# Routed experts in groups of two pairs: operations on 512 columns, six PSUM banks, the low halves on VectorE alone

## The edit

The 33 pairs become 17 groups of two pairs (the last has one), and silu, the two products, `mH` and `mL` work on both pairs of a group at once, 512 columns. `AB` holds three groups in six banks, and the routing's PSUM tiles lie inside `AB` and `DN`. `wH` and `wL` have four slots of two pairs. GpSimd's part goes; VectorE makes all low halves, one operation of 1536 columns for a group in the loop. The first high copy of the weights stands behind the second norm on ScalarE. In iteration g, ScalarE makes the two high copies of group g+3, and they wait for the slot's former group, that is for down(g-1). `wS` keeps 26 pairs, and the last seven are loaded over the first ones.

```diff
-    LOADS = [1, 1, 2, 4, 4] + [5] * 4 + [1]
-    GATES = [2, 4, 5, 11, 11]
+    NG = (NP + 1) // 2
+    members = lambda g: range(2 * g, min(2 * g + 2, NP))
+    LOADS = [1, 1, 2, 4, 4, 4, 5, 5, 6, 1]
+    GATES = [2, 4, 6, 10, 11]
-    RING, SLOTS, AHEAD, FRONT = 3, 6, 4, 4
+    RING, SLOTS, FRONT = 3, 4, 3
+    KEPT = sum(LOADS[:-2])
-        wS = sb("wS", [P, NP, W])
-        wH, wL = (sb(n, [P, SLOTS, W], F32R) for n in ("wH", "wL"))
+        wS = sb("wS", [P, KEPT, W])
+        wH, wL = (sb(n, [P, SLOTS, 2, W], F32R) for n in ("wH", "wL"))
-        AB = ctx.enter_context(nc.psum_tensor("e_AB", [P, RING, 2, OP], F32))
+        AB = ctx.enter_context(nc.psum_tensor("e_AB", [P, RING, 2, 2, OP], F32))
...
-            @block.gpsimd
-            def _(pool):
-                for e in range(FRONT):
-                    pool.wait_ge(s_wh, e + 1)
-                    pool.tensor_tensor(wL[:, e % SLOTS, :], wS[:, e, :], wH[:, e % SLOTS, :], ALU.subtract)\
-                        .then_inc(s_front, 1)
...                                       # TensorE
                 gate_up(0)
-                gate_up(1)
                 pe.wait_ge(s_comb, 1)
                 for s in range(OWN):
                     m = pe.transpose(GT[0:ROUTES, s * P:(s + 1) * P], comb[:, s, :], sh.ident[:])
                 m.then_inc(s_ct, 1)
-                for e in range(NP):
-                    if e + 2 < NP:
-                        gate_up(e + 2)
-                    down(e)
+                gate_up(1)
+                for g in range(NG):
+                    if g + 2 < NG:
+                        gate_up(g + 2)
+                    down(g)
...                                       # ScalarE
-                    if e >= SLOTS:
-                        act.wait_ge(s_dn, e - SLOTS + 1)
-                    act.copy(wH[:, e % SLOTS, :], wS[:, e, :]).then_inc(s_wh, 1)
+                    if e >= 2 * SLOTS:
+                        act.wait_ge(s_dn, e // 2 - SLOTS + 1)
+                    act.copy(wH[:, e // 2 % SLOTS, e % 2, :], wS[:, e % KEPT, :]).then_inc(s_wh, 1)
                 apply(0, lambda s: sh.y_own[:, s, :])
-                high_weights(0)
                 act.wait_ge(s_x, 1)
                 apply(1, lambda s: x[:, 1, s, :])
-                high_weights(1)
+                high_weights(0)
...
+                for g in range(NG):
+                    n = len(members(g))
+                    act.wait_ge(s_ab, g + 1)
+                    if g >= 2:
+                        act.wait_ge(s_mid, g - 1)
+                    act.activation(sg[:, g % 2, 0:n, :], AB[:, g % RING, 0:n, 0, :], ACT.Silu).then_inc(s_sg, 1)
+                    if g + FRONT < NG:
+                        for e in members(g + FRONT):
+                            high_weights(e)
+                    act.wait_ge(s_mid, g + 1)
+                    if g >= 2:
+                        act.wait_ge(s_dn, g - 1)
+                    act.copy(mH[:, g % 2, 0:n, :], mid[:, g % 2, 0:n, :]).then_inc(s_mh, 1)
...                                       # VectorE
+                def low_weights(g, b, n):
+                    dve.wait_ge(s_wh, 2 * g + b + n)
+                    if g >= SLOTS:
+                        dve.wait_ge(s_dn, g - SLOTS + 1)
+                    slot, e = slice(b, b + n), 2 * g + b
+                    return dve.tensor_tensor(wL[:, g % SLOTS, slot, :], wS[:, e % KEPT:e % KEPT + n, :],
+                                             wH[:, g % SLOTS, slot, :], ALU.subtract)
...
+                for g in range(NG):
+                    n = len(members(g))
...
+                    dve.wait_ge(s_ab, g + 1)
+                    dve.wait_ge(s_sg, g + 1)
+                    if g >= 2:
+                        dve.wait_ge(s_ml, g - 1)
+                        dve.wait_ge(s_mh, g - 1)
+                    dve.tensor_tensor(mid[:, g % 2, 0:n, :], AB[:, g % RING, 0:n, 1, :], gate[:, 2 * g:2 * g + n, :],
+                                      ALU.mult).then_inc(s_ug, 1)
+                    dve.wait_ge(s_ug, g + 1)
+                    dve.tensor_tensor(mid[:, g % 2, 0:n, :], sg[:, g % 2, 0:n, :], mid[:, g % 2, 0:n, :], ALU.mult)\
+                        .then_inc(s_mid, 1)
+                    if g + FRONT < NG:
+                        low_weights(g + FRONT, 0, len(members(g + FRONT))).then_inc(s_wl, 1)
+                    dve.wait_ge(s_mh, g + 1)
+                    dve.tensor_tensor(mL[:, g % 2, 0:n, :], mid[:, g % 2, 0:n, :], mH[:, g % 2, 0:n, :],
+                                      ALU.subtract).then_inc(s_ml, 1)
```

More of the change, by code:

```diff
@@ L1684, in own_experts @@
     GU, W = 2 * C * P, 2 * C * P + D
-    LOADS = [1, 1, 2, 4, 4] + [5] * 4 + [1]
-    GATES = [2, 4, 5, 11, 11]
+    NG = (NP + 1) // 2
+    members = lambda g: range(2 * g, min(2 * g + 2, NP))
+    LOADS = [1, 1, 2, 4, 4, 4, 5, 5, 6, 1]
+    GATES = [2, 4, 6, 10, 11]
     EARLY, AFTER = 5, [0, 0, 1, 1, 3]
     assert sum(LOADS) == sum(GATES) == NP and EARLY + sum(AFTER) == len(LOADS)
-    RING, SLOTS, AHEAD, FRONT = 3, 6, 4, 4
+    RING, SLOTS, FRONT = 3, 4, 3
+    KEPT = sum(LOADS[:-2])
+    assert KEPT % 2 == 0
     OP = OWN * P
@@ L1711, in own_experts @@
         gate = sb("gate", [P, NP, OP])
-        sg, ug, mid = (sb(n, [P, 2, OP]) for n in ("sg", "ug", "mid"))
-        mH, mL = (sb(n, [P, 2, OP], F32R) for n in ("mH", "mL"))
-        AB = ctx.enter_context(nc.psum_tensor("e_AB", [P, RING, 2, OP], F32))
+        sg, mid = (sb(n, [P, 2, 2, OP]) for n in ("sg", "mid"))
+        mH, mL = (sb(n, [P, 2, 2, OP], F32R) for n in ("mH", "mL"))
+        AB = ctx.enter_context(nc.psum_tensor("e_AB", [P, RING, 2, 2, OP], F32))
         DN = ctx.enter_context(nc.psum_tensor("e_DN", [P, OWN, TQ], F32))
-        TP = ctx.enter_context(nc.psum_tensor("e_TP", [P, C, OP], F32))
-        LG = ctx.enter_context(nc.psum_tensor("e_LG", [P, OWN, D], F32))
-        GT = ctx.enter_context(nc.psum_tensor("e_GT", [P, TQ], F32))
+        TP = AB[:, RING - 1, 0]
+        LG = AB[:, RING - 1, 1]
+        GT = DN[:, 0, 0:OP]
         s_load = [sem(f"load{i}") for i in range(len(LOADS))]
@@ L1726, in own_experts @@
         s_max, s_exp, s_link, s_comb, s_ct, s_gt = (sem(n) for n in ("max", "exp", "link", "comb", "ct", "gt"))
-        s_wh, s_front, s_wl, s_ab, s_sg, s_ug, s_mid, s_mh, s_ml, s_dn = (
-            sem(n) for n in ("wh", "front", "wl", "ab", "sg", "ug", "mid", "mh", "ml", "dn"))
+        s_wh, s_wl, s_ab, s_sg, s_ug, s_mid, s_mh, s_ml, s_dn = (
+            sem(n) for n in ("wh", "wl", "ab", "sg", "ug", "mid", "mh", "ml", "dn"))
         s_out = sh.stored
@@ L1743, in load @@
                     mine = slice(sum(LOADS[:n]), sum(LOADS[:n + 1]))
-                    sp.dma_start(wS[:, mine, :], weights[:, mine, :]).then_inc(s_load[n], 16)
+                    if mine.start == KEPT:
+                        sp.wait_ge(s_wl, (NP - KEPT + 1) // 2)
+                    home = slice(mine.start % KEPT, mine.start % KEPT + LOADS[n])
+                    sp.dma_start(wS[:, home, :], weights[:, mine, :]).then_inc(s_load[n], 16)
                 for n in range(EARLY):
@@ L1764, in _ @@
                 sp.wait_ge(s_out, 16)
-            @block.gpsimd
-            def _(pool):
-                for e in range(FRONT):
-                    pool.wait_ge(s_wh, e + 1)
-                    pool.tensor_tensor(wL[:, e % SLOTS, :], wS[:, e, :], wH[:, e % SLOTS, :], ALU.subtract)\
-                        .then_inc(s_front, 1)
             @block.tensor
             def _(pe):
[L1775 to L1790, removed]
-                    m.then_inc(s_ab, 1)
[L1793 to L1800, removed]
@@ new lines, in gate_up @@
+                def gate_up(g):
+                    pe.wait_ge(s_wh, members(g)[-1] + 1)
+                    pe.wait_ge(s_wl, g + 1)
+                    if g >= RING:
+                        pe.wait_ge(s_ug, g - RING + 1)
+                        pe.wait_ge(s_sg, g - RING + 1)
+                    for b in range(len(members(g))):
+                        cut = lambda t, i, c: t[:, g % SLOTS, b, (i * C + c) * P:(i * C + c + 1) * P]
+                        for i in (1, 0):
+                            k = 0
+                            for c in range(C):
+                                for u, v in split_passes(cut(wH, i, c), cut(wL, i, c), xH[:, c, :], xL[:, c, :]):
+                                    m = pe.matmul(AB[:, g % RING, b, i, :], u, v, start=(k == 0),
+                                                  stop=(k == 3 * C - 1))
+                                    k += 1
+                    m.then_inc(s_ab, 1)
@@ new lines, in down @@
+                def down(g):
+                    pe.wait_ge(s_ml, g + 1)
+                    for b, e in enumerate(members(g)):
+                        for s in range(OWN):
+                            qs = slice(s * P, (s + 1) * P)
+                            for k, (u, v) in enumerate(split_passes(mH[:, g % 2, b, qs], mL[:, g % 2, b, qs],
```

(31 more changed lines are left out.)

## The computation

```python
x = x + ln(attention_0(ln(x)));  x = x + ln(ffn_0(ln(x)))
x = x + ln(attention_1(ln(x)));  x = x + ln(experts(ln(x)))

def experts(h):                                   # h: tokens x 256
    shared = sigmoid(h @ sg.T) * ((silu(h @ wg.T) * (h @ wu.T)) @ wd.T)
    probs = softmax(h @ router.T)                 # 64 experts
    vals, idx = top_k(probs, 8)
    comb = scatter(vals / sum(vals), idx)         # tokens x 64
    out = 0
    for e in range(64):                           # inner width 64
        g, u = split(h @ gate_up[e].T)
        out += ((silu(g) * u) @ down[e].T) * comb[:, e]
    return out + shared
```

## Where the time went without the edit

| | |
|---|---|
| time, three executions | 1214.91, 1237.22 and 1290.88 us, median 1237.22 |
| profiled execution, span of its slowest core (core 1) | 1212.8 us (all cores 1201.3 to 1212.8) |
| expert stage on core 1 | about 1110.8 to 1212.8 us |
| first gate_up starts | 1123.0 us |
| TensorE idle before the gate_up of the third pair | 3.07 us, for GpSimd's `wL` |
| TensorE idle before the first down | 2.49 us |
| first down starts, last down ends | 1136.99 us, 1205.16 us |
| 1160 to 1203.5 us: TensorE, VectorE, ScalarE busy | 43.25, 40.58, 28.91 of 43.5 us |
| granted TensorE clock there | 1.00 |

### Profiler output for the unedited kernel

The page is one execution under the profiler, slowest core; times in us unless marked ns, Lnnn a source line. Parts: engine busy times, 40 slices in busy tenths (PEclk is TensorE's granted clock), DMA queues, the critical chain, the costliest instruction groups (busy, mean ns, idle before and its releaser), DMA issues. The chain is left out here.

```text
span 1212.7 us, 21303 instructions; the slowest of 8 cores (1201.3 to 1212.8 us)
## 1 busy us (share of the span) xinstructions
PE 1099.0 (91%) x7528; PEld 803.1 (66%) x7528; DVE 763.7 (63%) x1736; ACT 659.9 (54%) x1351; POOL 257.8 (21%) x375
## 2 busy tenths in 40 slices
PE   4988999999999999994999997899999999985797
PEld 4754444444444544433888887788888888874797
DVE  3488878888878788504445554655555555543597
ACT  4535667767676767643445642444443545343575
POOL 5011121212212212104212342412212231201100
PEclk9969999999999999956999998899999999997898
DMA  3131051322414040002001000101101100003770
GB/s 105 40 52 17 19 63 23 50 39 34 58 24 54 19 54 2 2 1 75 1 1 37 1 2 10 51 1 36 36 1 36 36 9 27 19 1 121 221 236 9
DMA packets 27267, 49.13 MB, mean 41 GB/s; under 512 B 4891, under 2 KB 20957, under 8 KB 25053
## 3 DMA queue, kind: packets, MB, share of 16 engines
q1 hardware_dynamic: 27165, 47.78, 18.1%
HBM read 34.59 MB, written 0.33 MB: 29 GB/s over the span
## 5 line engine op out<-in xcount | busy, mean ns | idle before, releaser
L784 DVE TENSOR_REDUCE x_own<-n_M 128x1 f32<-128x512 f32 (+3 forms) x640 | 345.7, 601 | 33.3 <-PE n_M L673 25.3
L699 PE MATMUL n_S<-queries,keys 64*128 64x512 f32 (+2 forms) x640 | 230.6, 444 | 10.4 <-ACT X L758 4.5
L673 PE MATMUL n_M<-keys,queries 62*128 62x512 f32 (+2 forms) x640 | 199.1, 425 | 9.1 <-PEq L343 2.3
L673 PEld LDWEIGHTS n_M<-keys,queries 62*128 62x128 f32 x640 | 111.6, 194 | 114.7 <-DVE x_own L784 92.7
L758 ACT ACTIVATE X<-n_S 128x512 f32<-128x512 f32 (+3 forms) x320 | 147.8, 543 | 65.2 <-PE n_S L699 64.7
L758 ACT ACTIVATE N<-n_S 128x512 f32<-128x512 f32 (+3 forms) x320 | 147.3, 544 | 60.1 <-PE n_S L699 59.7
L699 PEld LDWEIGHTS n_S<-queries,keys 64*128 64x128 f32 x640 | 110.4, 191 | 53.5 <-ACT N L758 22.3
L1533 ACT CAST w_ptH<-w_TR 128x512 fp32r<-128x512 f32 x80 | 46.9, 586 | 104.5 <-PE w_TR L1449 104.5
L1466 PE MATMUL w_O<-w_rowsH,w_ptH 128*128 128x256 f32 x320 | 96.1, 300 | 3.9 <-DVE w_ptL L1647 3.3
L1396 PE MATMUL w_S<-xH,w_reach 128*128 128x512 f32 x256 | 89.4, 401 | 1.7 <-DVE w_reach L1599 1.4
L1466 PE MATMUL w_O<-w_rowsH,w_ptL 128*128 128x256 f32 x320 | 90.3, 282 | 0.0
(11 more groups left out here) (278 smaller groups left out, 2506.8 us busy)
## 6 DMA issues: line engine op xcount, KB each, us to landing
e_wS<-in_expert_weights SPq DMA_DIRECT2D x4, 1920.0 KB, 21.0
X<-in_L_attn_x SPq DMA_DIRECT2D x8, 512.0 KB, 7.8
e_wS<-in_expert_weights SPq DMA_DIRECT2D x2, 1536.0 KB, 10.9
e_gate<-gates SPq DMA_DIRECT2D x4, 704.0 KB, 18.9
queries<-oL SPq DMA_DIRECT2D x128, 2.0 KB
mask_own<-in_L_gate_up SPq DMA_DIRECT2D x8, 256.0 KB, 2.8
keys<-xH SPq DMA_DIRECT2D x16, 128.0 KB, 4.7
queries<-xH SPq DMA_DIRECT2D x16, 128.0 KB, 5.4
```

The lines of the kernel that those rows point to most:

```text
L673: m = pe.matmul(out[:, 0:max(width, 2 * P)], ops.side(queries, h)[:, p % 2, i * P:(i + 1) * P], ops.side(keys, h)[:, p % 2, c * TQ:c * TQ ...
L699: m = pe.matmul(S[:, single % BANKS, at:TQ], ops.side(keys, h, 2)[:, p % 2, j * P:(j + 1) * P], ops.side(queries, h, 2)[:, p % 2, qi * TQ ...
L784: dve.tensor_reduce(pieces[:, k % 2, h, i % BQ, c:c + 1], src[:, 0:width], AX.X, ALU.max)\
```

## Timing with the edit

New time over old: 1.0144, so slower.

The kernel after takes 1238.08 us (median; before 1237.22), but medians of such scattered times hide the difference. In some executions of either kernel the cores of one half of the chip show a lower granted clock and take some per cent longer; all ratios here leave those out. So compared, it takes 1.0144 times the time before (95% interval 1.0100 to 1.0188), that is 12 to 23 us more. Its profiled execution took 1238.08 us, with 1236.3 us from the first to the last instruction of its slowest core.

The account below looks back on a forecast made before the run. Matmuls were taken to bound the loop in the last 100 us, at 4.20 us for two pairs. The new chain's +17 us and about -7 made +10 us, on 1222 us: 1232 us, range 1214 to 1260.

Parts of the forecast that it names:

- The main cause: Loop: high copies of group g+3 wait for down(g-1), ahead of mH and mL; a group takes 5.6 us, +17 us.
- The down: Loop: the down itself takes 1.4 us of a group's time, a third of 4.20.
- the rest of the circle: Loop, one down's end to the next's start: two copies, subtraction, mL on 512 columns and handing over, 4.2 us.
- The comparison: Loop of the kernel before: two pairs take 4.2 us, bound by the matmuls.
- from this come off ... about -7: Start and end: two idle stretches, 5.6 us, go partly, and the wait before the last down: about -7 us.
- The norm's part: Head, second norm: without GpSimd, and with the weight copy behind the root, about 1.9 us go.
- Most of that was lost again: Head: the first group's low halves stand ahead of the matmuls on VectorE, taking back most of the 1.9 us.
- The base: Whole kernel: time before put at 1222 us, from times of 1214.9 to 1290.9 and a profiled span of 1212.8.
- the circle overlaps with gate_up more than thought: Loop: only the head's gain is left; kernel ends about 6 us faster, at 1216; no chance of its own given.
- bring the granted clock down: Loop: gaps of 1.4 us in each 5.6 could cost 10 to 15 us more; no chance of its own given.

## Afterwards

### Why the prediction was right about the loop, and wrong about what comes off and the base

**The main cause, as forecast.** The kernel after is slower because the refill of its ring of weights waits for the down just before, and ScalarE and VectorE have to finish that refill before they make what the next down needs. The prediction said so: the high copies of the next group but two would wait for the down just before, stand ahead of mH and mL, and so close a circle that makes a group take 5.6 us instead of 4.2. It took 5.80. Over the first twelve groups, from the first down to the 13th, the kernel after needs 69.64 us, the kernel before for the same 24 pairs 52.25: +17.4 us, where +17 was forecast. That the slot's wait is the cause was shown both ways. With a fifth slot, and the grouping as it is, a group took 4.24 us and the kernel 1.0020 times the time before (0.9986 to 1.0055). The kernel before, ungrouped, with five slots instead of six, took 1235.0 us in its one execution beside 1217.7, with 2.73 us for a pair instead of 2.1.

That the sum met the size so closely is partly luck, as two errors of it cancel. The down was put at 1.4 us, a third of the 4.20 us of matmuls. Behind a gap it took 1.70 us, and 1.41 us where it followed other matmuls directly; the rest of the circle measured 4.10 us, with 4.2 forecast. The comparison was put at 4.2 us for two pairs, and it was 4.35 on average, as the granted clock of the kernel before was only 0.68 to 0.75 in the first 6 us of its loop.

**A rival that fell.** One could hold that operations on 512 columns make the round trip of a group too long for TensorE's lead. The five-slot kernel has the same operations and runs at TensorE's pace. With VectorE's low half of the weights moved behind mL, and the slots left at four, a group took 4.64 us: the circle lost the subtraction of 1.76 us and got mH, 0.62 us.

**The step that failed: "from this come off ... about -7".** The prediction took about 7 us off the +17 for two idle stretches of TensorE at the start, partly (5.6 us), and for the wait before the last down. In the trace before these are 3.07, 2.49 and 0.94 us, 6.5 in all, so even if all of them had gone it would not have been 7. In the trace after all three are still there, 2.27, 2.05 and, ahead of the last down but one, 0.95 us:

```profile
1138.54 0.36 PE L1783 MATMUL e_AB<-e_xH,e_wH 128*128 128x256 f32 x1 [2.27 <-DVE e_wL L1903]
1146.48 0.39 PE L1796 MATMUL e_DN<-e_wH,e_mH 128*128 128x256 f32 x1 [2.05 <-DVE e_mL L1958]
1226.07 0.38 PE L1796 MATMUL e_DN<-e_wH,e_mH 128*128 128x256 f32 x1 [0.95 <-DVE e_mL L1958]
```

So they gave 1.2 us. What came off in all is 3.8 us, measured on the slowest cores: from the stage's start to the first down it is 26.2 us before and 25.8 after, -0.4 us; from the 13th group's down to the last 12.6 instead of 15.9, -3.3 us; the end -0.1. So the stage rises by 13.6 us (102.0 to 115.6) where 10 was forecast. The -3.3 us at the end is not a wait that went. Groups of two make TensorE's lead six pairs of gate_up ahead of the first down instead of three, so three pairs (1.42 us each at full clock) have moved from the end of the stage to its start, and the start got no longer by them.

The norm's part came as forecast, 1.8 us from the stage's start to the first transposes (8.8 us before, 6.9 after). Its small operation took 1.46 us beside GpSimd and 0.16 us without it: in the kernel after, and also in the first norm of the kernel before, 4 us earlier on the same core. By the Trainium skill, "SBUF — State Buffer", section "Who interferes with whom", VectorE and GpSimd share a pair of ports under an exclusive lock; the trace before agrees in so far as the long operation ended with GpSimd's (1118.37 and 1118.36 us). Most of that was lost again before the first down, as the prediction said: the first group's gate_up waits for two low halves on VectorE, and the first down stands behind three groups instead of three pairs.

**The base.** The prediction added its +10 to 1222 us, a value that it chose between the profiled span and the median of the three times known, and gave 1232 us as the likeliest time. Against that median, 1237.22, its 1232 reads as 0.4% faster, although its own sum is a rise, and the kernel became 1.4% slower. Against its own base the forecast was a ratio of 1.008; measured was 1.0144 (1.0100 to 1.0188). The time of 1238.08 is inside the range of 1214 to 1260 and 16 us above the base, not 10. The median over the cores of the stage time rises by 14.2 us, and the ratio asks for 12 to 23. What of that may exceed 14 can't be told from these runs: the slowest core entered the stage at 1110.8 us before and at 1120.8 after, while the median core entered it at 1107.4 in both, and the code ahead of the stage is the same.

**The two risks named.** One was that the circle overlaps with gate_up more than thought, and the kernel ends about 6 us faster. It did not come: gate_up runs beside the 4.10 us of ScalarE and VectorE and shortens none of them, as each waits for the one before. The other was that gaps of 1.4 us in each 5.6 bring the granted clock down. It did not come either: the clock was 1.00 through the whole loop, with TensorE busy 54.2 of 69.6 us.

**Where the gain of the grouping went.** Before, TensorE was busy 67.2 of 68.2 us in the loop. Fewer and larger operations on VectorE and ScalarE (63 and 45 us busy before, 52 and 35 after) free engines that ended no wait. Even with the circle open by the fifth slot the kernel only equals the kernel before. Its loop keeps TensorE's 4.24 us, and in its trace a late load of weights cost one core about 5.8 us, 2.8 idle and 3.0 at a lower clock. That an earlier load would make it faster than the kernel before is not shown.

### What to carry to other kernels

When the depth of a ring and the distance by which it is filled ahead are changed together, compare their difference: here six slots less four ahead became, in groups, four less three, and the refill waited for the previous step instead of the one before that. Then write down for each engine what stands in its program between that wait and the operation for which the next step waits; if this plus the step is longer than the bottleneck engine's own work, it sets the pace, whatever the engines' busy shares say. Before an operation is moved to break such a circle, add up the circle of the new order too, through every pair of engines: moving both refills behind the urgent work closed a second one of 5.24 us.

The Trainium skill, "Perfetto Trace Analysis", section "Optimization Strategy", says that the same gap repeating on the engine that should be saturated can mean that there isn't enough SBUF or PSUM for the next tile. The trace after agrees: about 1.3 us of idle TensorE ahead of the downs, 18.4 us in 14 waits, and with one more slot a single one of 2.8 us is left in the loop, behind a load. The same gap shrank without any more room too, when only the order of the operations was changed (4.64 us for a group instead of 5.80).

### What the runs showed of the hardware that was not expected

- A pace of TensorE with a gap of about 1.3 us in every 5.80 kept the granted clock at 1.00 for 69.6 us. In the kernel with five slots TensorE sat idle for 2.82 us until 1160.11, after 17 us in which it was busy throughout, and was granted 0.50 from 1160.1 to 1165 us.
- A down, the same twelve matmuls at a granted clock of 1.00, took 1.41 us where it followed other matmuls directly (five slots) and 1.70 us behind a gap (kernel after), by the modelled ends of matmuls.
- Between the modelled end of a down and the start of the copy that it releases lie only 0.08 us (1188.82 to 1188.90), so a hand-over costs little; the circle is made of the operations.
- The chain of waits can name the wrong operations inside a circle: it booked 0.65 us as "issue" and 0.50 us as silu where VectorE's 1.76 us subtraction ran.
